# Linear attention on one Trainium2 core: value products in column groups, clips on GpSimd

**Trace summary.** One profiled execution on the slowest core, in us unless ns is written; L12 is line 12 of the kernel. 1 busy time (PEld: TensorE's weight loads), 2 busy tenths in 40 slices (PEclk: granted clock), 3 DMA queues, 4 the chain that ended last, 5 costly groups with the idle time before them and its releaser, 6 DMA issues.

```text
span 1574.0 us, 24133 instructions
## 1 busy us (share of the span) xinstructions
PE 1474.1 (94%) x7262; PEld 1064.6 (68%) x7263; DVE 789.7 (50%) x2531; ACT 585.9 (37%) x1110; POOL 440.8 (28%) x464
## 2 busy tenths in 40 slices
PE   3999998999999999999889999999999999999995
PEld 2888887667667667666566767676767677766663
DVE  5466766300000000002657879795879786635443
ACT  1344443321221221223434363544353444345553
POOL 5446442400000000022443314140512021025555
PEclk9999998999999999999979999998999999799998
DMA  6301112252342432430103002020101013125331
GB/s 239 85 27 38 31 43 93 83 180 84 109 141 83 132 118 83 157 100 21 41 27 134 27 16 62 7 68 2 55 14 68 1 41 108 41 75 161 99 88 41
DMA packets 75179, 118.96 MB, mean 76 GB/s; under 512 B 10114, under 2 KB 56945, under 8 KB 74066
## 3 DMA queue, kind: packets, MB, share of 16 engines
q1 hardware_dynamic: 59650, 81.14, 16.4%
q0 software_dynamic: 15440, 36.73, 7.2%
HBM read 79.80 MB, written 41.07 MB: 77 GB/s over the span
## 4 chain that ended last, share of the span: by engine, by line
PE 82%; DVE 8%; issue 5%; ACT 3%; POOL 1%; DMA 1%; DVEq 0%; POOLq 0%; ACTq 0%; SPq 0%
PE banks L1519 14%; PE banks L1508 14%; PE banks L1322 6%; PE banks L1610 5%; PE banks L1596 4%; PE banks L1334 4%; PE banks L504 4%; PE banks L1370 4%; PE banks L1349 4%; PE banks L1351 3%; PE banks L1350 3%; PE banks L1379 2%; PE banks L521 2%; PE banks L562 2%; PE banks L1410 2%
## 5 line engine op out<-in xcount | busy, mean ns | idle before, releaser
L1519 PE MATMUL banks<-lin_w_area,all_big 128*128 128x256 f32 x1024 | 225.7, 381 | 2.4 <-ACT all_big L1797 0.8
L1508 PE MATMUL banks<-lin_xT_area,lin_w_area 128*128 128x512 f32 x512 | 223.6, 593 | 2.4 <-ACT lin_xT_area L1806 1.4
L1519 PEld LDWEIGHTS banks<-lin_w_area,all_big 128*128 128x128 f32 x1024 | 193.2, 190 | 32.6 <-issue 5.5
L1797 ACT ACTIVATE all_big<-banks,all_b1T 128x512 f32<-128x512 f32 x128 | 87.7, 687 | 319.3 <-PE banks L1508 319.3
L1673 ACT ACTIVATE lin_w_area<-banks,all_f_shift,all_f_scale 128x512 f32<-128x512 f32 x128 | 99.4, 777 | 265.6 <-PE banks L1322 265.6
L1508 PEld LDWEIGHTS banks<-lin_xT_area,lin_w_area 128*128 128x128 f32 x512 | 96.8, 190 | 117.4 <-issue 92.7
L1962 DVE TENSOR_TENSOR lin_x_area<-banks,all_causal 128x768 f32<-128x768 f32 x128 | 122.1, 954 | 19.6 <-PE banks L1351 9.3
L2200 DVE TENSOR_TENSOR lin_y_area<-banks,lin_b_area 128x256 f32<-128x256 f32 x64 | 27.2, 425 | 194.1 <-PE banks L1519 194.1
L1334 PEld LDWEIGHTS banks<-lin_w_area 64*128 64x128 f32 x512 | 41.6, 191 | 120.9 <-issue 97.8
L1955 DVE SCALAR_TENSOR_TENSOR lin_w_area<-lin_w_area,all_f_weight 128x512 f32<-128x512 f32 x128 | 115.5, 903 | 6.2
L1256 POOL DMA_DIRECT2D out_moe<-lin_y_area x16 | 12.3, 768 | 366.2 <-issue 366.2
(11 more groups left out here) (315 smaller groups left out, 2610.5 us busy)
## 6 DMA issues: line engine op xcount, KB each, us to landing
lin_w_area<-in_L_ffn_W_dram SPq DMA_DIRECT2D x32, 1024.0 KB, 7.9
rows_moe<-lin_w_area SPq DMA_DIRECT2D x8, 1024.0 KB, 11.6
lin_x_area<-rows_moe SPq DMA_DIRECT2D x16, 512.0 KB, 9.6
out_moe<-lin_y_area POOLq DMA_DIRECT2D x16, 512.0 KB, 8.6
lin_xn<-rows_moe SPq DMA_DIRECT2D x39, 128.0 KB, 2.1
all_big<-in_L_ffn_expert_w_dram SPq DMA_DIRECT2D x8, 512.0 KB, 7.0
lin_y_area<-all_h SPq DMA_DIRECT2D x8, 512.0 KB
lin_late_area<-in_L_ffn_expert_w_dram SPq DMA_DIRECT2D x8, 512.0 KB, 5.8
```

The source lines that it names most:

```text
L1508: ins = pe.matmul(H_BANKS[n % 2], W1[q][:, k, n * P:(n + 1) * P], mxT[q][:, k, :], start=k == 0, stop=k == DC - 1)
L1519: ins = pe.matmul(Y_BANKS[t % 2][:, 0:D], hT[q][:, k, t * P:(t + 1) * P], W2[q][:, k, :], start=k == 0, stop=k == HC - 1)
L1797: act.activation(hT[q][:, n, :], H_BANKS[n % 2], ACT.Gelu, bias=c.b1T[:, bass.ds(e * HC + n, 1)])\
```

**Old kernel.**

- median of 3 runs: 1579.5 us (1576.54 to 1585.3)
- profiled execution: its own time, and its span: 1575.65 us, 1574.0 us
- PE, PEld busy: 1474.1 us (94%), 1064.6 us (68%)
- DVE, ACT, POOL busy: 789.7, 585.9, 440.8 us
- mean granted TensorE clock: 0.969 of full speed

**Task.**

```python
def _compute_features(z, omega, quad_nodes, quad_weights):
    ...
    zn = z / jnp.maximum(nrm, 1e-12)
    proj = jnp.einsum('bhtd,rhdm->rbhtm', zn, omega)
    inv_sqrt_m = 1.0 / math.sqrt(M)
    poly = proj ** 2 * inv_sqrt_m
    ...
    exp_arg = jnp.clip(proj * sqrt_2s - s, -20.0, 20.0)
    prf = jnp.exp(exp_arg) * inv_sqrt_m
    sqw = jnp.sqrt(jnp.maximum(quad_weights, 0.0)).reshape(R, 1, 1, 1, 1)
    fused = poly * prf * sqw
    ...
def step(carry, inp):
    kv_s, k_s = carry
    qc, kc, vc = inp
    kv_prod = jnp.einsum('bhtf,bhtd->bhtfd', kc, vc)
    kv_cum = jnp.cumsum(kv_prod, axis=2) + kv_s[:, :, None]
    k_cum = jnp.cumsum(kc, axis=2) + k_s[:, :, None]
    ctx = jnp.einsum('bhtf,bhtfd->bhtd', qc, kv_cum)
    den = jnp.maximum(jnp.einsum('bhtf,bhtf->bht', qc, k_cum), 1e-06)
    out_c = ctx / den[..., None]
    return ((kv_cum[:, :, -1], k_cum[:, :, -1]), out_c)
```

**Change tried.** The value product is turned round. The values of two heads, with zeros beside them, become the stationary operand (128 rows, 32 columns, one column group of TensorE), and the masked attention moves through it; the four column groups hold two heads' values and two strips of ones, which give the denominators. The result is already transposed, so the transposes of the context go; the denominators of a pair are gathered, inverted once, spread over partitions by four products, and multiplied into the context. The square root of the quadrature weight goes into the scale of ScalarE's square (two square roots of it at setup), so that VectorE's product of features is a plain multiply. The clip of the exponentials moves from VectorE to GpSimd in all pairs but the first, and GpSimd's other work of a pair is spread over the units. Heads are paired in another order, and some buffers share memory.

```diff
+QUAD = 32
+
+
+def unit_head(g, hh):
+
+    block, i = g // 4, g % 4
+    return block * 8 + 2 * (i // 2 * 2 + hh) + i % 2
+
+
+def head_unit(h):
+
+    place, kind = h % 8 // 2, h % 2
+    return h // 8 * 4 + place // 2 * 2 + kind, place % 2
 
 
...
+            if dst is c.f_weight:
+                step.run(dve.tensor_copy(clip[:], root[:]))
+                step.run(dve.tensor_scalar(big[:], clip[:], 1e-30, None, ALU.max))
+                rsqrt(dve, step, root[:], big[:], tmp[:])
+                step.run(dve.tensor_tensor(root[:], root[:], clip[:], ALU.mult))
+            f = 1.0 if dst is c.f_scale else 1.0 / FEAT ** 0.5
...
-    V1 = HD + 1
+    SLOT = QUAD // (2 * TT * 2)
...
+        def trim(j, u):
+
+            wait_apart(pool, c.passed, s["ex_ready"], made(j, u, "ex_ready"))
+            pool.tensor_scalar(ex[u % RING][:], ex[u % RING][:], EXP_LO, EXP_HI, ALU.max, ALU.min)\
+                .then_inc(s["trimmed"], 1)
+
...
-        def pair(j, place, finish, prepare, after, fetching):
-            if after:
-                add_experts(j + 2)
-            if place:
-                send(j - 2)
-            if prepare:
-                unit_vectors(j + 1)
-            if fetching:
-                refetch(j + 3)
-            if place:
-                count_sent(j - 2)
-            if after:
-                add_bout(j + 2)
+        def opening_pair():
+            add_experts(2)
+            unit_vectors(1)
+            wait_apart(pool, c.passed, s["h_summed"], 3)
+            read_places(3)
+            fetch_rows(3, 0, PT)
+            for u in range(LEAD):
+                trim(0, UNITS + u)
+                if u < 2:
+                    fetch_rows(3, PT + 2 * u, PT + 2 * u + 2)
+            add_bout(2)
+
+        def pair(j, place, prepare, after, fetching):
+            for u in range(UNITS):
+                if u + LEAD < UNITS or prepare:
+                    trim(j, u + LEAD)
+                if after and u == 3:
+                    sum_rows(j + 2)
+                if after and u == 4:
+                    add_rows(j + 2)
+                if place and u == 6:
+                    ready_rows(j - 2)
+                    send_rows(0, 2)
+                if place and u == 7:
+                    send_rows(2, PT)
+                if prepare and u in (9, 10):
+                    unit_vectors(j + 1, (u - 9,))
+                if place and u == 10:
+                    count_sent(j - 2)
+                if fetching and u == 11:
+                    wait_apart(pool, c.passed, s["h_summed"], j + 3)
+                    read_places(j + 3)
+                if fetching and 11 <= u < 15:
+                    fetch_rows(j + 3, 2 * (u - 11), 2 * (u - 10))
+                if after and u == 15:
+                    add_bout(j + 2)
+
+        def build_sel():
+
+            pool.memset(sel[:], 0.0).then_inc(s["sel_zeroed"], 1)
+            wait_apart(pool, c.passed, s["sel_zeroed"], 1)
+            for k in range(4):
+                for half in two:
+                    at = sel[:, k, half * 2 * QUAD:(half + 1) * 2 * QUAD].rearrange("p (c t i) -> p c t i", c=2, t=2)
+                    pool.affine_select(out=at, in_=at, compare_op=ALU.not_equal, fill=1.0,
+                                       base=(half - 1) * 2 * QUAD - 2 * SLOT * k, channel_multiplier=1,
+                                       pattern=[[-QUAD, 2], [-SLOT, 2], [0, HD]]).then_inc(s["sel_built"], 1)
 
...
             pe.wait_ge(s["a_masked"], made(j, u, "a_masked"))
             if u % HALF == 0:
-                pe.wait_ge(s["ctx_ready"], j * (UNITS // HALF) + u // HALF + 1)
-            at, v = attn[u % AT_RING], vone[q]
-            for hh in two:
-                head = 2 * g + hh
-                k = head % HEADS % (2 * HALF)
-                out = [AV_BANK[:, (t * 2 * HALF + k) * V1:(t * 2 * HALF + k + 1) * V1] for t in two]
-                pe.matmul(out[0], at[:, hh, 0, :], v[:, p, 0, head, :], start=True, stop=True)
-                pe.matmul(out[1], at[:, hh, 1, :], v[:, p, 0, head, :], start=True, stop=False)
-                ins = pe.matmul(out[1], at[:, hh, 2, :], v[:, p, 1, head, :], start=False, stop=True)
+                pe.wait_ge(s["av_read"], j * PARTS + u // HALF + 1)
+            if u == 0 and first(j):
+                pe.wait_ge(s["strip_ready"], 2)
+            at, v = attn[u % AT_RING], vz[q]
+            kind = g % 2
+            slot = (2 * p + g // HALF) * 2 + kind
+            ones_at = QUAD - SLOT * (slot + 1)
+            for t, cols in ((0, (0, T)), (1, (P, T))):
+                begin, end = kind == 0 and t == 0, kind == 1 and t == TT - 1
+                for hh in two:
+                    head = unit_head(g, hh)
+                    at_row = head % 8 // 2 * QUAD
+                    v_at = head // 2 * 3 * HD + kind * HD
+                    pe.matmul(AV_BANK[at_row:at_row + QUAD, cols[0]:cols[1]], v[:, p, t, v_at:v_at + QUAD],
+                              at[:, hh, 2 * t:2 + t, :], start=begin, stop=end)
+                for hh in two:
+                    at_row = (unit_head(g, hh) % 8 // 2 + 2) % 4 * QUAD
+                    ins = pe.matmul(AV_BANK[at_row:at_row + QUAD, T + cols[0]:T + cols[1]],
+                                    strip[:, ones_at:ones_at + QUAD], at[:, hh, 2 * t:2 + t, :], start=begin, stop=end)
...
-        def turn_context(j, q):
-            pe.wait_ge(s["ctx_ready"], j * (UNITS // HALF) + UNITS // HALF + AHEAD["ctx_ready"])
+        def spread_dens(j):
+            pe.wait_ge(s["den_known"], j + 1)
             for p in two:
-                turn_tiles(pe, c, E[p], ctxv[q][:, p * TT:(p + 1) * TT], DC).then_inc(s["ctx_turned"], 1)
-
-        def project(j):
+                for k in range(DC):
+                    ins = pe.matmul(E[p][:, k * T:(k + 1) * T], sel[:, 2 * p + k, :], rden[:], start=True, stop=True)
+                ins.then_inc(s["den_spread"], 1)
+
...
-            act.activation(pr2[u % RING][:], F_BANK, ACT.Square).then_inc(s["pr2_ready"], 1)
+            act.activation(pr2[u % RING][:], F_BANK, ACT.Square, scale=c.f_weight[:]).then_inc(s["pr2_ready"], 1)
 
...
-        def copy_context(j):
-            for p in two:
-                act.wait_ge(s["ctx_turned"], turn(j, p))
-                act.activation(ctxT[p][:].rearrange("p k t -> p (k t)"), E[p][:], ACT.Copy)\
-                    .then_inc(s["ctxT_ready"], 1)
+        def copy_values(j, q, part):
+
+            act.wait_ge(s["av_made"], made(j, part * HALF + HALF - 1, "av_made"))
+            act.activation(ctxT[q][part // 2][:, part % 2, :], AV_BANK[:, 0:T], ACT.Copy).then_inc(s["av_kept"], 1)
 
...
         def features(j, u):
 
-            dve.wait_ge(s["ex_ready"], made(j, u, "ex_ready"))
-            dve.tensor_scalar(ex[u % RING][:], ex[u % RING][:], EXP_LO, EXP_HI, ALU.max, ALU.min)\
-                .then_inc(s["clipped"], 1)
-            dve.wait_ge(s["clipped"], made(j, u))
+            if first(j) and u < UNITS:
+                dve.wait_ge(s["ex_ready"], made(j, u, "ex_ready"))
+                dve.tensor_scalar(ex[u % RING][:], ex[u % RING][:], EXP_LO, EXP_HI, ALU.max, ALU.min)\
+                    .then_inc(s["clipped"], 1)
+                dve.wait_ge(s["clipped"], made(j, u))
+            else:
+                dve.wait_ge(s["trimmed"], made(j, u) - UNITS)
             dve.wait_ge(s["pr2_ready"], made(j, u, "pr2_ready"))
             dve.wait_ge(s["a_made"], freed(j, u))
-            dve.scalar_tensor_tensor(feat[u % RING][:], ex[u % RING][:], c.f_weight[:], pr2[u % RING][:],
-                                     ALU.mult, ALU.mult).then_inc(s["feat_ready"], 1)
+            dve.tensor_tensor(feat[u % RING][:], ex[u % RING][:], pr2[u % RING][:], ALU.mult)\
+                .then_inc(s["feat_ready"], 1)
 
         def mask(j, u):
 
...
                 c.causal[:].rearrange("p b t -> p (b t)").unsqueeze(1).to_broadcast([P, 2, 3 * P]),
                 ALU.mult).then_inc(s["a_masked"], 1)
 
-        def context(j, q, part):
-
-            dve.wait_ge(s["av_made"], made(j, part * HALF + HALF - 1, "av_made"))
-            av = AV_BANK[:, 0:TT * 2 * HALF * V1].rearrange("p (t h e) -> p t h e", t=TT, e=V1)
-            step.run(dve.tensor_scalar(den[:], av[:, :, :, HD], 1e-6, None, ALU.max))
-            step.run(dve.reciprocal(den[:], den[:]))
-
-
-            out = ctxv[q][:, part // 2 * TT:(part // 2 + 1) * TT, part % 2 * P:(part % 2 + 1) * P]
-            dve.tensor_tensor(out.rearrange("p t (h e) -> p t h e", e=HD), av[:, :, :, 0:HD],
-                              den[:].unsqueeze(3).to_broadcast([P, TT, HEADS // 2, HD]), ALU.mult)\
-                .then_inc(s["ctx_ready"], 1)
-
+        def add_dens(j, part):
+
+            dve.wait_ge(s["av_kept"], j * PARTS + part + 1)
+            made_now = AV_BANK[:, T:2 * T]
+            if part == 0:
+                if not first(j):
+                    dve.wait_ge(s["den_known"], j)
```

(148 more changed lines are left out.)

15 lines of the change are left out of this document (5 added, 10 removed).

**After the run.** Run time went up by 1.7%.

The changed kernel takes 1607.26 us (median of 4 runs, 1604.23 to 1610.0); the kernel before, run beside it, 1580.34 us. The ratio is 1.0168, 95% interval 1.0131 to 1.0205: slower, though by its interval not surely by 2%, and above the forecast range. The profiled execution after took 1605.03 us, its span is 1603.4 us.

A forecast was written before the change was run, and what follows sets the result against it. The prediction took TensorE to bound the second layer's attention; from 1579.5 us it took 61 us for the value product and added 10 us for GpSimd's waits and the spreading of denominators, giving about 1528 us, range 1490 to 1600.

The forecast's parts named there:

- TensorE bounds the stretch: From about 720 to 1360 us, the second layer's attention of 128 units, TensorE is busy over nine tenths of the time.
- the old value product: In each attention unit, twelve TensorE passes, each loading a 128x128 attention tile to move 17 columns: 1.44 us, all critical.
- Four column groups share a round as two row halves do: In a unit's new value product, sixteen passes in four column groups overlap: 2 x 0.32 + 2 x 0.16 = 0.96 us.
- 61 us less over 128 units: In the second layer's attention, the new value product saves 0.48 us a unit, 61 us in all.
- a clip of perhaps 1 us a unit: The clip moved to GpSimd, off the path, takes perhaps 1 us a unit; VectorE's clip took 0.50 us.
- takes 10 us off: Allowance against the gain, 10 us, for clips held up in GpSimd's in-order work and for the spreading of denominators.
- Waits for rows and lengths hold up a clip: GpSimd works in order, so its waits for rows and lengths can delay a clip; within the 10 us allowance.
- The way to slower: In the new value product only two column groups overlap: 1.92 us a unit, 1641 us in all; slower had chance 0.17.

**Why the prediction was wrong.**

The main cause of the slowdown is the clip of the exponentials on GpSimd. It takes 1.91 us there (VectorE took 0.50) and lies between the exponential and the features of every unit but those of the first pair; VectorE's multiply into features waited 121.9 us for it in all. With the clip alone put back on VectorE the kernel took 1547 us instead of 1607, faster than the kernel before (1583 in that session). So the measured time is 1583, less 36 us by the rest of the change, plus 60 us by the clip.

Point by point:

- *TensorE bounds the stretch, and the old value product, 1.44 us a unit, lies on its path.* Right.
- *Four column groups share a round as two row halves do, so a unit's values cost 0.96 us.* Right in kind, and cheaper than estimated: 0.79 us. The two strips of ones of a round add only 0.01 us to its two value groups, and the four rounds took 0.35, 0.21, 0.11 and 0.11 us where the estimate had twice 0.32 and twice 0.16. The Trainium skill, "TensorE: Matmul & The Clock Gate", Part 3, says that small products in distinct column groups run concurrently; the trace agrees.
- *61 us less over 128 units.* The chain's 0.65 us a unit would even be 83 us. What the whole change but the clip gave, the clip left on VectorE, is 36 us. In the stretch TensorE's busy time did fall by 73 us (580 to 507), but its idle time rose by 45 (23 to 68): once TensorE is quicker, VectorE, busy 473 of 575 us, holds it up more (TensorE's wait for the mask rose from 17.5 to 51.9 us). The sum took a saving on TensorE as if nothing stood close behind it.
- *GpSimd gets a clip of perhaps 1 us a unit, and with the spreading of denominators that takes 10 us off.* This is the step that failed, twice over. The length was halved from a 1024-column multiply of 2.0 us, as if a clip with two operations cost as much per column as that multiply; it takes 1.91 us for 512 columns. And the clip was called work off the path. Every feature needs it: VectorE waited 121.9 us for it, and what stands behind that wait in VectorE's queue reached TensorE late: with the clip cut to 64 columns and 0.42 us TensorE's wait on the denominators' sum fell from 29.8 to 0.8 us and that on the mask from 44.6 to 34.2, and the kernel took 1518 us. At the length that was assumed the price would have been less, but above the 10 us: with the clip cut to 256 columns and 1.06 us the kernel took 1545 us, 26 us more than with 64, and no less than with the whole clip on VectorE (1547). The price of the moved clip is 60 us with the new value product (1607 against 1547); with the old one it is 57 us (1640 against 1583) together with the spread of GpSimd's work and the weight in the squares' scale.
- *Waits for rows and lengths hold up a clip.* Not shown, and at most the smaller part: with GpSimd's long sums cut to an eighth the kernel still took 1584 us, 23 us less, while the clip's length is worth 89 us (1607 to 1518). VectorE's wait for the clip did not change with the sums (121.5 us against 121.9). Another way is in the trace: with the long clip GpSimd's two-input work ran beside VectorE's norm and routing and stretched ten small instructions there from 0.17 to about 2 us, and with the clip at 64 columns none was stretched. How much of the 60 us that is was not tried apart.
- *The way to slower: only two groups overlap, 1641 us.* The right side for the wrong reason: four overlap. What came true, features waiting for GpSimd, was touched on in the prediction and priced, with the spreading of denominators, at 10 us.

The idle time is not the whole cost. Of the 90 us by which the short clip shortens the stretch, 56 are idle time of TensorE and 34 are busy time on the same work, which ran at a granted clock of 0.93 with the long clip and 0.99 with the short one. With the old value product the busy time is even the larger part of what the moved clip costs: 47 of 62 us, at 0.89 against 0.96.

That the spread of GpSimd's other work, or the weight in the squares' scale, helps by itself was not tried apart.

**What to carry to other kernels.**

Before moving an elementwise step from one engine to another to relieve the first, time that very operation on the new engine and ask whether the consumer waits for it: a step between two others of every unit is latency, however idle its engine is (GpSimd was busy 401 of 632 us here). When an engine on the path is made faster, look at the busy share of the next engine in the loop, and count the gain only down to it. And where waits open on TensorE, look at the granted clock too: here the lower clock added 34 us to 56 us of idle time, and 47 to 15 with the old value product.

**What the hardware showed that was not expected.**

GpSimd's clip by columns: 0.42 us for 64, 1.06 for 256, 1.91 for 512, so 3.3 ns a column and about 0.2 us beside, worked out from the three runs. Its two-input multiply of 1024 columns took 2.0 us in the kernel before, 2.0 ns a column: the clip with one input and two operations is dearer than the multiply. The Trainium skill, "GPSIMD Engine Reference", section 4.1, calls one-input work on GpSimd roughly line-rate; here the measurement differs: this clip is 4.7 times as long as VectorE's shortest (1.91 against 0.41 us).

A small instruction of VectorE can last until a long two-input one of GpSimd ends. From the timeline of the changed kernel:

```profile
1034.58 2.86 POOL L1237 TENSOR_TENSOR all_h<-all_h,lin_late_area 128x1024 f32 x1
...
1035.35 2.12 DVE L2177 TENSOR_SCALAR lin_tv<-lin_psum_p 128x4 f32<-128x4 f32 x1
...
1039.60 5.40 PE L1476 MATMUL banks<-all_wqkvT,lin_turned_area 128*128 128x256 f32 x16 [3.29 <-DVE lin_slot_i L371]
```

Four columns took 2.12 us, and ended at 1037.47, just after GpSimd's sum (1037.44); in the kernel before all eight of these instructions took 0.17 us. In the stretch ten instructions on four columns, four of this line and six of the norm's, took 1.90 to 2.13 us, each ending within 0.04 us of one of GpSimd's two-input sums or multiplies. With the long sums cut this line took 0.20 us on average, while the norm's six, beside multiplies that were not cut, still took 1.90. The routing behind it then kept TensorE waiting 3.29 us. The Trainium skill, "GPSIMD Engine Reference", section 1, says that the two engines share interfaces to SBUF; the trace agrees, though it shows only the ends that fall together and not the interface.

TensorE's clock fell after gaps: in the stretch it was granted at 0.96 before and 0.93 after, and 0.99 with the short clip. It did not go by the sum of idle time alone: with the old value product and the clip on GpSimd TensorE was idle for only 38 of 665 us, and the clock was 0.89; why is open. Two windows of the changed kernel (length, busy times, granted clock, DMA share, GB/s):

```profile
1013.50:1016.80 3.30, 3.30 (x18) 1.33 (x12) 3.19 (x7) 0.60 (x1) 0.83 (x1) 0.50 0.00 0
1017.30:1023.00 5.70, 5.70 (x32) 2.62 (x32) 4.59 (x16) 2.13 (x6) 1.78 (x1) 1.00 0.02 4
```

In the first, after TensorE had stood idle for 3.64 us up to 1013.03 (the clock of the 13 us before was 1.00), the clock is at its lower level, 1.2 GHz, though TensorE is busy throughout: the two passes of a projection took 2.08 us there and 1.02 in the second window, at 2.4 GHz.
